# A decoder layer's pair products by diagonal, with new transfers, banks and orders of work, on eight cores

### Which function is being tuned?

```python
def _rope(x): ...                      # halves of each head rotated by position
q, k, v = (einsum('btm,hmd->bthd', x, w) for w in (w_aq, w_ak, w_av))   # x 16x128x256, 16 heads of 128
s = einsum('bihd,bjhd->bhij', _rope(q), _rope(k)) / 128                 # causal mask, softmax -> p
x = layernorm(x + einsum('bhij,bjhd->bihd', p, v) @ w_ao)

# k = v = ctx, q = x: 16 groups of 8 channels
kv  = einsum('bhil,bhjl->bijhl', k_, v_)          # products of all pairs (i, j) within a group
y   = causal convolution over l of kv with ssm_kernel[h], plus kv * D[h]
u   = einsum('bijhl,bhil->bjhl', y, q_)           # u_j = sum over i of y_ij * x_i
x = layernorm(x + u)

shared = silu(x @ shared_gate_w) * (x @ shared_up_w) @ shared_down_w
probs  = sigmoid of the 2 largest of x @ router_w, 0 for the other 6 experts
h      = silu(gate) * up, with gate, up = split(probs * x @ gate_up_w)
x = layernorm(x + shared + sum over the 8 experts of h @ down_w)
```

### What was edited?

The pairs of a group are laid out by diagonal (offset 0 to 4, cyclic) where they had been laid out by triangle row. The context arrives doubled, so a diagonal is a plain window of 8 channels, and GpSimd makes a step's pairs in two instructions where it took eight. ScalarE copies y with most diagonals twice, in three copies per step. The turned x1 is written twice per group into PSUM and read from there (no copy to SBUF). VectorE makes eight terms per channel in four instructions of 128x512 per sequence; GpSimd makes none. For sequence 0 VectorE adds the terms in a tree (1024, 512, 256 and 256 columns); for sequence 1 TensorE adds the eight rows by transposing them onto x1 in PSUM.

The first transfers read arrays that are contiguous in memory; the constants are cut into the rotation tables and the rest; the order of all loads is new, with the values of head group 0 ahead of the second pair's queries and keys. The values of head group 0 are split into high and low parts; its queries and keys stay plain. PSUM banks are dealt anew (values and y share one, turned probabilities have their own, both sequences' output sums share one), the experts' gates rotate over three banks, and the order of work on each engine is new; output projections and down projections are cut into a high and a low part that are queued apart.

```diff
-PAIRED = GDIM * (GDIM + 1) // 2
+DIAGONALS = GDIM // 2
+PAIRED = DIAGONALS * GDIM + GDIM // 2
+SPREAD = 2 * DIAGONALS * GDIM
+TERMS = GDIM
-WHOLE_NAMES = ["q0a", "q0b", "k0a", "k0b", "v0"]
+WHOLE_NAMES = ["q0a", "q0b", "k0a", "k0b"]
+def window(t, offset, *dims):
+    return bass.AP(tensor=t.tensor, offset=t.offset + offset, ap=[list(t.ap[0])] + [list(d) for d in dims])
...
 @block.sync
+            load_xT()
             load("q0a")
+            load_consts()
             load("k0a")
-            sp.dma_start(consts, consts_d).then_inc(consts_in, 16)
+            load_tables()
+            load("v0")
             load("q0b")
             load("k0b")
-            load("v0")
...
 @block.gpsimd make_kv(step)
-                for i in range(GDIM):
-                    j, n = pairs_from(i), GDIM - i
-                    m = nc.gpsimd.tensor_tensor(to[:, :, :, j:j + n], src[:, :, :, i:],
-                                                src[:, :, :, i:i + 1].to_broadcast([P, KV_GROUPS, BLK * LOCAL, n]), ALU.mult)
+                own = window(ctx, at, (run, runs), (0, DIAGONALS), (1, GDIM))
+                other = window(ctx, at, (run, runs), (1, DIAGONALS), (1, GDIM))
+                nc.gpsimd.tensor_tensor(window(kv, to_at, (PAIRED, runs), (GDIM, DIAGONALS), (1, GDIM)), own, other, ALU.mult)
...
 @block.scalar copy_y(s)
-                nc.scalar.copy(to, ps_y[:, 0:len(groups) * PER_GROUP]).then_inc(y_copied, 1)
+                nc.scalar.copy(to, src)
+                nc.scalar.copy(again, src_again)
+                nc.scalar.copy(middle, src_middle).then_inc(vy_copied, 1)
-            def put_x1(b): ...
-                nc.scalar.copy(z[b][:, :, GDIM], src).then_inc(x1_put, 1)
...
 @block.vector
-            def upper_products(b, first, end): ...
-            def last_products(b): ...
-            def sum_products(b): ...
+            def make_terms(b, k):
+                half, at, x_at = TERMS // 2, (k * LOCAL + b) * SPREAD, k * DIM
+                back = window(y, at, (2 * GDIM - 1, half), (per_group, GROUPS), (1, GDIM))
+                x_back = window(ps_x1[b], x_at + GDIM, (-1, half), (2 * GDIM, GROUPS), (1, GDIM))
+                nc.vector.tensor_tensor(z[b][:, k, 0:half], back, x_back, ALU.mult).then_inc(term_set[b], 1)
+                ahead = window(y, at + GDIM, (2 * GDIM, half), (per_group, GROUPS), (1, GDIM))
+                x_ahead = window(ps_x1[b], x_at + 1, (1, half), (2 * GDIM, GROUPS), (1, GDIM))
+                nc.vector.tensor_tensor(z[b][:, k, half:], ahead, x_ahead, ALU.mult).then_inc(term_set[b], 1)
+            def add_terms():
+                nc.vector.tensor_tensor(rows[:, :, 0:4], rows[:, :, 0:4], rows[:, :, 4:8], ALU.add).then_inc(term_set[0], 1)
+                nc.vector.tensor_tensor(rows[:, :, 0:2], rows[:, :, 0:2], rows[:, :, 2:4], ALU.add).then_inc(term_set[0], 1)
+                nc.vector.tensor_tensor(rows[:, :, 0], rows[:, :, 0], rows[:, :, 1], ALU.add).then_inc(term_set[0], 1)
+                nc.vector.tensor_tensor(z[0][:, :, 0], z[0][:, :, 0], own, ALU.add).then_inc(u_set, 1)
             cross(1)
+            set_lo("v0")
...
             rotate(3)
+            set_lo("k1")
...
 @block.tensor
             def turn_x1(b):
-                    mm = nc.tensor.transpose(ps_x1[b][:, k * P:(k + 1) * P], x1[b][:, k * P:(k + 1) * P], ident)
+                    for c in range(2):
+                        mm = nc.tensor.transpose(to[:, k, :, c], x1[b][:, k * P:(k + 1) * P], ident)
+            def add_rows(k):
+                for r in range(TERMS):
+                    if r == TERMS // 2:
+                        pe.wait_ge(term_set[1], 2 * k + 2)
+                    row = z[1][:, k, r].rearrange("p g c -> p (g c)")
+                    mm = nc.tensor.matmul(ps_n[1][:, DIM + k * P:DIM + (k + 1) * P], row, ident, is_transpose=True, start=False,
+                                          stop=k == BLK - 1 and r == TERMS - 1, skip_group_check=True)
```

More of the change, by code:

```diff
@@ L47, with copied, g_bank, h_bank @@
 KV_GROUPS = GROUPS // KV_STEPS
[L51 to L56, removed]
 WAKE_PRODUCTS = 11
 H_GROUPS = [[(0, 3), (3, 7), (7, 9)], [(0, 3), (3, 7), (7, 8), (8, 9)]]
-H_READY = [[2, 4, 5], [2, 4, 5, 6]]
 PIECES = [[(0, 2), (2, 4), (4, 6), (6, 8)], [(0, 2), (2, 4), (4, 6), (6, 7), (7, 8)]]
-GATED_BEFORE = (0, len(PIECES[0]) + 1)
-TURNED_BEFORE = (0, len(H_GROUPS[0]))
 DOWN_PIECES = [slice(0, 4), slice(4, EXPERTS + 1)]
-WHOLE_NAMES = ["q0a", "q0b", "k0a", "k0b", "v0"]
-SPLIT_NAMES = ["o0"]
+VY_ORDER = ["v00", "v01", "v10", "v20", "v11", "v21", "y0", "y1", "y2", "v30", "y4", "v31", "y3", "y5"]
+G_ORDER = [(0, 0), (0, 1), (0, 2), (0, 3), (0, 4), (1, 0), (1, 1), (1, 2), (1, 3), (1, 4), (1, 5)]
+H_ORDER = [(0, 0), (0, 1), (0, 2), (1, 0), (1, 1), (1, 2), (1, 3)]
+G_BANKS, H_BANKS = 3, 2
+FIRST_NAMES = ["q0a", "q0b", "k0a", "k0b", "v0"]
+WHOLE_NAMES = ["q0a", "q0b", "k0a", "k0b"]
+SPLIT_NAMES = [n for n in FIRST_NAMES if n not in WHOLE_NAMES] + ["o0"]
 SPLIT_NAMES += [t + str(hg) for hg in range(1, HEAD_GROUPS) for t in "qkvo"]
 SPLIT_NAMES += ["gs"] + [f"g{e}" for e in range(EXPERT_PAIRS)] + [f"d{i}" for i in range(len(DOWN_PIECES))]
+def copied(name):
+    return VY_ORDER.index(name) + 1
+ALL_Y = max(copied(f"y{s}") for s in range(len(CONV)))
+def g_bank(b, i):
+    return G_ORDER.index((b, i)) % G_BANKS
+def h_bank(b, g):
+    return H_ORDER.index((b, g)) % H_BANKS
+def piece_of(b, expert):
+    return next(i for i, (first, end) in enumerate(PIECES[b]) if first <= expert < end)
+def h_needed(b, at):
+    return 1 if at == 0 else piece_of(b, at - 1) + 2
+def group_of(b, at):
+    return next(g for g, (first, end) in enumerate(H_GROUPS[b]) if first <= at < end)
 def rope_tables():
@@ L166, in program @@
     x2 = [over_w0(f"x2_{b}", [P, DIM]) for b in range(LOCAL)]
+    tanh, sig, top_atf = ([over_w0(f"{n}{b}", [P, TOPK]) for b in range(LOCAL)] for n in ("tanh", "sig", "top_atf"))
+    top_at = [over_w0(f"top_at{b}", [P, EXPERTS], mybir.dt.uint32) for b in range(LOCAL)]
+    warm_out = over_w0("warm_out", [P, 1])
     assert over_w0.offset <= w_at[1]
@@ L182, in program @@
+    assert over_swp.offset <= swp_end
     bank = [nc.alloc_psum_tensor(f"bank{i}", [P, WIDE], F32)[:] for i in range(8)]
-    ps_r = [bank[b][:, 0:DIM] for b in range(LOCAL)]
-    ps_qk = bank[2:4]
-    ps_v = ps_pT = bank[4]
+    ps_r = [bank[0][:, b * DIM:(b + 1) * DIM] for b in range(LOCAL)]
+    ps_qk = bank[1:3]
+    ps_v = ps_y = bank[3]
+    ps_pT = bank[4]
     ps_s = [bank[5], bank[7]]
[L187 to L190, removed]
@@ L241, in weights @@
             return down[:, at, 0], down[:, at, 1], down_raw[:, at, 1]
-        at = slice(EXPERTS * DIM, GU_COLS) if i == "s" else slice(int(i) * PAIR, (int(i) + 1) * PAIR)
-        return gu_hi[:, :, at], gu_lo[:, :, at], gu_raw[:, :, at]
+        return gu[i]
     def rotated_of(i, t, j, half):
@@ L288, in load_toe @@
                 if first >= TOE_HELD:
-                    sp.wait_ge(convolved, max(s for s in range(len(CONV)) if CONV[s][0] < end - TOE_HELD) + 1)
-                sp.dma_start(toe[:, first % TOE_HELD:(end - 1) % TOE_HELD + 1], toe_d[:, first:end]).then_inc(toe_in[i], 16)
-            sp.dma_start(xT_raw, xT_d).then_inc(xT_in, 16)
+                    for s in range(len(CONV)):
+                        if any(first <= g + TOE_HELD < end for g in CONV[s]):
+                            sp.wait_ge(convolved[s], 1)
@@ L425, in mix, with put_x, out_proj_hi, out_proj_lo @@
                 mm.then_inc(mixed, 1)
-            def put_x(b):
+            def put_x():
                 pe.wait_ge(consts_in, 16)
-                pe.wait_ge(ctx_x_in, 2 * 16)
-                nc.tensor.matmul(ps_r[b], ident, x_tok[:, b], start=True, stop=False)
-            def out_proj(i):
+                pe.wait_ge(xT_in, 16)
+                for k in range(BLK):
+                    nc.tensor.matmul(ps_r[1][:, k * P:(k + 1) * P], xT_raw[:, k, 1], ident, is_transpose=True, start=k == 0, stop=False,
+                                     skip_group_check=True)
+            def out_proj_hi(i):
                 hg, b = UNITS[i]
-                pe.wait_ge(lo_set[f"o{hg}"], 1)
+                pe.wait_ge(parts_set[f"o{hg}"], 2)
                 pe.wait_ge(o_hi, i + 1)
+                if i > LAST_OF_BATCH[0]:
+                    pe.wait_ge(sum_added, 1)
                 both = wo[hg % RING][0]
-                first = i == FIRST_OF_BATCH[b] and not X_PUT[b]
                 for j in range(HEADS_AT_ONCE):
                     for a in range(2):
-                        nc.tensor.matmul(ps_r[b], oT[i % 2][0][:, j * P:(j + 1) * P], both[:, j, a],
-                                         start=first and j + a == 0, stop=False)
+                        nc.tensor.matmul(ps_r[b], oT[i % 2][0][:, j * P:(j + 1) * P], both[:, j, a], start=False, stop=False,
+                                         skip_group_check=True)
+            def out_proj_lo(i):
+                hg, b = UNITS[i]
```

(113 more changed lines are left out.)

894 lines of the change are left out of this document (395 added, 499 removed).

### What does the profiler show before the change?

One profiled execution on the slowest core, in us unless ns is written; L12 is line 12 of the kernel. 1 busy time (PEld: TensorE's weight loads), 2 busy tenths in 40 slices (PEclk: granted clock), 3 DMA queues, 4 the chain that ended last, 5 costly groups with the idle time before them and its releaser, 6 DMA issues.

```text
span 127.6 us, 2277 instructions; the slowest of 8 cores (125.4 to 127.6 us)
## 1 busy us (share of the span) xinstructions
PE 111.6 (87%) x792; PEld 99.0 (78%) x792; DVE 95.8 (75%) x248; ACT 57.4 (45%) x147; POOL 57.8 (45%) x72
## 2 busy tenths in 40 slices
PE   6766989999999999999999799695389998999950
PEld 6644738799899998998989799595379787987950
DVE  0206994979989899889995828599958998776731
ACT  4100319719826788433436676875013243226600
POOL 0000076999996952589066562576813400110010
PEclk9999999999999999999999999999655799999999
DMA  3999999995999920018997000000000000000101
GB/s 96 80 197 411 328 329 349 232 290 186 303 208 256 346 89 0 5 51 234 225 302 257 4 0 0 5 0 5 0 0 0 0 0 5 0 0 0 41 0 41
DMA packets 8122, 15.55 MB, mean 122 GB/s; under 512 B 560, under 2 KB 4272, under 8 KB 8112
## 3 DMA queue, kind: packets, MB, share of 16 engines
q1 hardware_dynamic: 8112, 15.42, 41.5%
HBM read 15.16 MB, written 0.26 MB: 121 GB/s over the span
## 4 chain that ended last, share of the span: by engine, by line
PE 43%; DVE 21%; DMA 16%; issue 10%; ACT 3%; SPq 2%; POOL 1%; POOLq 0%; DVEq 0%; ACTq 0%
DMA gu_raw<-in_gu 9%; DMA consts<-in_consts 7%; DVE u L1023 5%; PE bank L368 5%; PE bank L398 4%; PE bank L370 4%; PE bank L369 4%; PE bank L464 3%; PE bank L424 3%; PE bank L442 3%; DVE z L1003 2%; PE bank L465 2%; PE bank L605 2%; DVE bank L916 2%; DVE rot L926 2%
## 5 line engine op out<-in xcount | busy, mean ns | idle before, releaser
L910 DVE TENSOR_TENSOR crossed<-bank,consts 128x512 f32<-128x512 f32 x16 | 11.0, 688 | 8.5 <-DMA consts<-in_consts 5.6
L1233 POOL TENSOR_TENSOR prob<-prob,rinv 128x512 f32<-128x512 f32 x8 | 9.3, 1158 | 13.4 <-DVE rinv L943 13.4
L1228 POOL TENSOR_TENSOR wq_lo<-wq_raw,wq_hi 128x1024 fp32r<-128x1024 f32 x3 | 7.1, 2376 | 16.4 <-ACT wq_hi L715 16.4
L732 ACT ACTIVATE prob<-prob,nmax 128x128 f32<-128x128 f32 x32 | 12.5, 392 | 4.3 <-DVE nmax L937 4.3
L916 DVE TENSOR_TENSOR bank<-bank,consts 128x512 f32<-128x512 f32 x16 | 11.2, 698 | 0.3
L926 DVE TENSOR_TENSOR rot<-bank,crossed 128x512 f32<-128x512 f32 x16 | 11.0, 689 | 0.4
L1243 POOL TENSOR_TENSOR kv<-ctxT 128x128 f32<-128x128 f32 (+7 forms) x32 | 10.2, 357 | 0.0
L442 PE MATMUL bank<-wo_both,oT_hi 128*128 128x256 f32 x64 | 10.1, 305 | 0.0
L937 DVE CUSTOM_DVE_ANT_0 prob<-bank,consts 128x128 f32<-128x128 f32 x32 | 7.3, 285 | 3.6 <-PE bank L398 3.6
L398 PEld LDWEIGHTS bank<-rot 64*128 64x128 f32 x128 | 7.8, 187 | 2.6 <-DVE rot L926 1.4
L398 PE MATMUL bank<-rot 64*128 64x128 f32 x128 | 9.3, 285 | 0.5 <-DVE rot L926 0.5
(11 more groups left out here) (129 smaller groups left out, 331.7 us busy)
## 6 DMA issues: line engine op xcount, KB each, us to landing
wv_raw<-in_w_v SPq DMA_DIRECT2D x4, 512.0 KB, 9.3
wo_raw<-in_w_o SPq DMA_DIRECT2D x4, 512.0 KB, 9.1
gu_raw<-in_gu SPq DMA_DIRECT2D x4, 512.0 KB, 11.6
wq_raw<-in_w_q SPq DMA_DIRECT2D x3, 512.0 KB, 6.6
wk_raw<-in_w_k SPq DMA_DIRECT2D x3, 512.0 KB, 5.4
toe<-in_toe SPq DMA_DIRECT2D x2, 640.0 KB, 7.8
toe<-in_toe SPq DMA_DIRECT2D x2, 384.0 KB, 10.2
down_raw<-in_down SPq DMA_DIRECT2D x1, 640.0 KB, 9.3
```

The lines of the kernel that those rows point to most:

```text
L732: e = nc.scalar.activation(prob[i % 2][:, j], prob[i % 2][:, j], ACT.Exp, bias=nmax[i % 2][:, j:j + 1], scale=-1.0, accum_out=rsum[i % 2][ ...
L910: nc.vector.tensor_tensor(to, at, sines.unsqueeze(2).to_broadcast([P, 2, LOCAL, SEQ]), ALU.mult).then_inc(cross_set, 1)
L1228: nc.gpsimd.tensor_tensor(lo, raw, hi.bitcast(F32), ALU.subtract).then_inc(lo_set[name], 1)
L1233: nc.gpsimd.tensor_tensor(p, p, r, ALU.mult).then_inc(normed, 1)
```

### How fast was the old version?

| what | value |
|---|---|
| median of 3 runs | 129.69 us (129.52 to 130.21) |
| profiled execution, its own time | 129.44 us |
| its span, slowest core (core 2) | 127.6 us |
| spans of the 8 cores | 125.4 to 127.6 us |
| busy, TensorE (matmul) | 111.6 us, 87% |
| busy, VectorE | 95.8 us, 75% |
| busy, ScalarE | 57.4 us, 45% |
| busy, GpSimd | 57.8 us, 45% |
| chain that ended last, by engine | PE 43%, DVE 21%, DMA 16%, issue 10% |
| bytes moved | 15.55 MB |

### What was predicted before the run?

The prediction took the wait chain through VectorE at the hand-over from attention to the experts as the bound; -1.7 - 1.5 - 1.5 - 0.5 + 0.2 = -5.0 us gave 124.7 us, range 120.5 to 130.0.

### Faster or slower?

The kernel now needs 5.1% less time.

The changed kernel is faster: its time is 0.949 of the kernel before (95% interval 0.944 to 0.954), which on 129.7 us is 123.1 us, 6.6 us less. Only executions with both dies undisturbed are compared; half of the changed kernel's executions took 132 to 133 us, with two cores of a die at a granted clock of 0.83, and are left out.

The account below looks back on a forecast made before the run.

Parts of the forecast that it names:

- Sequence 0's products and sum: Hand-over from attention to experts: VectorE's products and sum for sequence 0 shrink from 7.12 to about 5.4 us, gaining 1.7 us.
- Sequence 1's sum off VectorE: Hand-over to the experts: the 2.76 us sum becomes TensorE transposes, mostly hidden behind later terms; 1.5 us gained.
- The clock: TensorE between 88 and 100 us: a shorter wait shortens or avoids the slow clock; half of 3 us counted, 1.5 gained.
- Attention and the start: Before the hand-over: 0.5 us gained by GpSimd's relief and earlier high parts, 0.2 us lost to VectorE's subtractions, net of cheaper values.
- GpSimd's relief and earlier high parts: GpSimd's lighter load and earlier high parts of the output projections: perhaps 0.5 us gained.
- The subtractions at the start: VectorE, 12 to 30 us: two added 1.22 us subtractions, one given back later, partly offset by TensorE's cheaper values; 0.2 us lost.
- The way to the other side: Subtractions delay first rotations 2.4 us, full TensorE never recovers, y copies cancel products' gain: about 131.5 us; slower, chance 0.12.

### Why was the prediction right in the total and wrong in where it came from?

The forecast was 124.7 us (120.5 to 130.0), faster; measured are 123.1 us, a ratio of 0.949 (0.944 to 0.954). The main cause of the 6.6 us is a joint one. Attention delivers x1 of sequence 0, the normalised result that the product stage multiplies into y, 4.2 us earlier in the mean of the cores (5.0 in the median, 74.7 us after 79.6), and a shorter product stage, laid clear of GpSimd, passes that on. Neither part gives it alone. With the new product stage alone, put into the old order of work and cleared of GpSimd's subtractions, the time was 1.003 of before; with the old product stage alone put back into the changed kernel it was 1.029, though x1 came as early (74.1 us).

**Sequence 0's products and sum, forecast to go from 7.1 to 5.4 us, 1.7 us gained.** Right as a stage: from x1's statistics to x2's the kernel takes 10.0 us, 12.2 before. The pieces came as priced (four of 0.68, then 1.21, 0.69, 0.42 and 0.42 us); the prediction's own prices add up to 5.5 us and not 5.4. From the first product to x2's statistics 2.5 us were gained, and ahead of it 0.35 us lost, as the normalisation of x1 takes 1.12 us beside a GpSimd product of probabilities, 0.38 before. What the step left out is that a VectorE addition with both operands in SBUF is held while GpSimd runs a subtraction there. With the new stage put into the old order, additions of 256 columns took 2.44 and 2.45 us and the kernel got slower, 1.012. The Trainium skill ("SBUF — State Buffer", section "Who interferes with whom") states that a VectorE instruction with two SBUF inputs contends with a GpSimd instruction that reads SBUF, that the ports they share are an exclusive lock, that the order of issue decides which of them waits, and that a reduction never contends on this chip; the trace agrees, with 2.44 us beside a subtraction against 0.42 us without, and with the old 4.13 us reduction that ran beside subtractions of 2.36 us. The kernel before showed the price already: its three column products took 1.42 us beside GpSimd's products in sequence 0 and 0.57 us without them in sequence 1. The change has no subtraction on GpSimd while the tree runs, which the prediction neither saw nor priced.

**Sequence 1's sum off VectorE, 1.5 us gained.** The stage from x2 of sequence 0 to x2 of sequence 1 is 2.3 us shorter (15.8 to 13.4 us), but most of that is no gain. The last gate of sequence 0 (1.4 us of TensorE) and a turn of hidden values (0.5 us) stood inside this stage and now stand behind it, where TensorE is busy for 16.9 of 17.1 us and the stage is 2.0 us longer. From x2 of sequence 0 to the output the two together give 0.2 us. With the sum put back on VectorE as a tree the stage grew by 2.8 us, so in the new order this sum is on the path; but next to nothing of the forecast term is left at the output.

**The clock, 1.5 us.** Mis-sized. Before, the granted clock averaged 0.59 from 88 to 100 us on the slowest core and 1.00 on another of the same execution, which takes 1.2 us less from x1's statistics to the output; after, it is 1.00 there. Keeping TensorE busy in the wait, and nothing else, gave 0.995 (0.988 to 1.002) and brought that way down to 42.1 us on all cores, from 42.9 in the mean: 0.8 us, and 1.3 us on the slowest.

**Attention and the start: 0.5 us gained, 0.2 us lost.** This is the step that failed. The prediction took the stretch before x1 as nearly unchanged: half a microsecond from GpSimd's relief and earlier high parts, against the two subtractions. It measured 4.2 us in the mean. The first rotation starts 1.5 us earlier, with its tables in a transfer of their own and the first arrays contiguous; with the first transfers alone the kernel before took 0.989 (0.979 to 0.999), and on the four cores where the clock allows the comparison 1.1 us of the earlier start reached x1. And the page showed what the prediction did not use: TensorE is full from 13 us to x1, so all that is taken from it, or put behind x1, counts. Up to x1 it stands still 2.6 us less and works 2.8 us less; one convolution of three groups moved behind x1 (1.4 us, 3 x 0.46) is the largest item that I can name. How the rest divides was not tried. That such moves are not free was shown by moving two convolutions behind x1 in the kernel before: x1 came 1.6 us earlier and the end 2.6% later (1.015 to 1.037), because mix and convolution shared a PSUM bank and y was late. The change puts y into the values' bank.

**The subtractions at the start as a loss.** Not seen: with the values of head group 0 left plain again in the changed kernel, and so without the subtraction, the time was 0.950 beside 0.949.

**The way to the other side (131.5 us).** The prediction's strongest way to come out slower was a delayed start that a full TensorE never makes up. It did not come; the start was earlier. The premise, that TensorE is full and makes little up, was right, and worked for the change.

The total came near because two errors cancelled in part, which is luck. By the means, sequence 1 and the clock were forecast at 3.0 us and gave 0.2 us from x2 of sequence 0 on, 2.8 us too little; attention was forecast at 0.3 us and gave 4.2 us, 3.9 us too much; sequence 0's stage gave 2.1 us for 1.7.

What stays open: whether another queue order would let the new product stage pay in the old attention, and how much less the old product stage would lose in the new one if GpSimd's subtractions stood clear of it. That one part alone makes the gain is excluded only for the orders that ran; a share for each part is not defined by these runs, since the parts do not add.

### What carries over to other kernels?

Where one engine is full up to a milestone, count its work and its idle time up to there in both orders before pricing the new arithmetic: that was 4.2 of 6.6 us here. Before VectorE instructions with two SBUF operands replace a reduction, look at what GpSimd runs at that moment, and move it or read one operand from PSUM; the same stage was worth 2.8 us or cost 1.8 us, and 4.0 of these 4.6 us were two additions held by GpSimd. Follow a local gain to the last instruction: of 2.8 us won between x1 and x2, 1.9 us were lost within the next stage. And before a shorter stage is called a gain, look whether work has moved across its border: 1.9 us of TensorE did here.

### What did the runs show of the hardware that was not expected?

- Small VectorE instructions are held too. The conversion of two indices per partition took 1.80 us beside a GpSimd subtraction and 0.17 us where GpSimd did nothing. In the changed kernel the same conversion takes 1.33 us and the normalisation of x1 from SBUF, beside a GpSimd product of probabilities, 1.12 us, 0.38 before; the products that read x1 from PSUM take 0.68 us beside GpSimd's 2.38 us subtraction. The holding goes both ways: GpSimd's subtraction of 2.36 us stretched to 2.78 and 3.37 us. Here are the changed kernel's lines (timeline of core 3, both engines):

```profile
89.28 2.38 POOL L1236 TENSOR_TENSOR gu_lo<-gu_raw,gu_hi 128x1024 fp32r<-128x1024 f32 x1
...
90.36 1.33 DVE L1044 CAST top_atf<-top_at 128x2 f32<-128x2 uint32 x1
...
91.62 2.38 POOL L1236 TENSOR_TENSOR down_both<-down_raw,down_both 128x1024 fp32r<-128x1024 f32 x1
91.80 0.67 DVE L1009 TENSOR_TENSOR z<-y,bank 128x512 f32<-128x512 f32 x1
```

- The clock differs by chip for the same kind of kernel. On one chip the granted clock averaged 0.81 to 0.93 from 20 to 50 us on every core of every variant, with TensorE full, and the kernel before took 131.7 us; on the others it was 1.00 there on every core, and the kernel before took 129.7 to 130.6 us. The rows of the changed kernel with VectorE's tree for sequence 1, on that chip, core 2:

```profile
20.00:30.00 10.00, 10.00 (x81) 9.24 (x82) 7.90 (x28) 5.77 (x19) 8.07 (x4) 0.81 0.89 267
30.00:40.00 10.00, 10.00 (x70) 9.01 (x70) 8.44 (x13) 5.01 (x9) 8.42 (x8) 0.81 0.79 226
```

The Trainium skill ("TensorE: Matmul & The Clock Gate", section "Seeing it yourself") states a third state of the clock, 13/16 for a whole die, once three of its cores run dense matmuls; the 0.81 of these rows agrees, and the chips that stayed at 1.00 with all eight cores full show that a kernel need not meet it.
